# Attention kernel on one core: PV four steps behind, directly behind the scores, and all probability blocks turned through DRAM

**Profiler page.** One profiled execution on the slowest core, in us unless ns is written; L12 is line 12 of the kernel. 1 busy time (PEld: TensorE's weight loads), 2 busy tenths in 40 slices (PEclk: granted clock), 3 DMA queues, 4 the chain that ended last, 5 costly groups with the idle time before them and its releaser, 6 DMA issues.

```text
span 826.0 us, 12667 instructions
## 1 busy us (share of the span) xinstructions
PE 819.4 (99%) x4198; PEld 698.1 (85%) x4198; DVE 591.0 (72%) x982; ACT 386.7 (47%) x957; POOL 264.5 (32%) x239
## 2 busy tenths in 40 slices
PE   9999999999999999999999999999999999999998
PEld 7888888888888888888888888888888888888997
DVE  6865835845857787777777777767776777688873
ACT  5643633542552355845444544454445444473221
POOL 0000000000000002955555555555555555352221
PEclk9999999999999999999999999999999999999999
DMA  8446546748976446476766666667656655750331
GB/s 307 182 153 207 171 153 212 214 153 183 225 262 190 145 159 232 142 234 187 208 204 185 183 209 204 179 192 210 205 168 203 208 169 173 236 191 1 80 113 64
DMA packets 126464, 150.67 MB, mean 182 GB/s; under 512 B 13120, under 2 KB 80576, under 8 KB 126144
## 3 DMA queue, kind: packets, MB, share of 16 engines
q1 hardware_dynamic: 126400, 149.87, 59.3%
HBM read 97.91 MB, written 51.91 MB: 181 GB/s over the span
## 4 chain that ended last, share of the span: by engine, by line
PE 98%; DMA 1%; issue 0%; SPq 0%; ACT 0%; DVEq 0%; DVE 0%
PE ps L1324 18%; PE ps L1326 18%; PE ps L1325 18%; PE ps L1466 7%; PE ps L1468 7%; PE ps L1467 7%; PE ps L1432 7%; PE ps L1377 7%; PE ps L1517 1%; PE ps L1516 1%; PE ps L1515 1%; PE ps L1562 1%; PE ps L1561 1%; PE ps L1560 1%; PE ps L1335 1%; PE ps L1333 1%
## 5 line engine op out<-in xcount | busy, mean ns | idle before, releaser
L639 ACT ACTIVATE part<-ps 128x512 f32<-128x512 f32 x138 | 82.6, 598 | 294.7 <-PE ps L1326 294.7
L545 POOL TENSOR_TENSOR probs<-probs,row_scale 128x512 f32<-128x512 f32 x64 | 67.5, 1055 | 183.0 <-DVE row_scale L1160 182.8
L545 POOL TENSOR_TENSOR bias_mask<-room,mask_neg 128x512 f32<-128x512 f32 x64 | 74.3, 1162 | 123.1 <-DMA room<-bias 123.1
L1466 PE MATMUL ps<-wo_hi,at_hi 128*128 128x512 f32 x256 | 102.4, 400 | 0.0
L790 ACT ACTIVATE probs<-probs,neg_max 128x128 f32<-128x128 f32 x256 | 99.1, 391 | 3.2 <-DVE neg_max L1143 3.1
L1468 PE MATMUL ps<-wo_hi,at_lo 128*128 128x512 f32 x256 | 100.2, 391 | 0.0
L1467 PE MATMUL ps<-wo_lo,at_hi 128*128 128x512 f32 x256 | 99.6, 389 | 0.0
L1102 DVE TENSOR_TENSOR resid<-ps,resid 128x512 f32<-128x512 f32 x128 | 84.9, 684 | 18.5 <-PE ps L1468 18.4
L1324 PE MATMUL ps<-wide_hi,kw_hi 128*128 128x512 f32 x224 | 96.5, 431 | 0.0
L1326 PE MATMUL ps<-wide_hi,kw_lo 128*128 128x512 f32 x224 | 87.9, 392 | 0.0
L1325 PE MATMUL ps<-wide_lo,kw_hi 128*128 128x512 f32 x224 | 87.5, 391 | 0.0
(11 more groups left out here) (137 smaller groups left out, 1697.5 us busy)
## 6 DMA issues: line engine op xcount, KB each, us to landing
k_room<-stage SPq DMA_DIRECT2D x64, 256.0 KB, 2.2
v_room<-stage SPq DMA_DIRECT2D x64, 256.0 KB, 2.6
room<-k_room SPq DMA_DIRECT2D x64, 256.0 KB, 2.9
room<-v_room SPq DMA_DIRECT2D x64, 256.0 KB, 3.4
turn_room<-blocks_t SPq DMA_DIRECT2D x248, 64.0 KB, 1.8
probs_t<-turn_room SPq DMA_DIRECT2D x62, 256.0 KB, 3.9
kraw<-wqk SPq DMA_DIRECT2D x30, 512.0 KB, 5.0
room<-wv SPq DMA_DIRECT2D x16, 512.0 KB, 5.9
```

Source lines behind the costliest of these rows:

```text
L545: return nc.gpsimd.tensor_tensor(o, a, b, op)
L639: return nc.scalar.activation(o, i, ACT.Copy)
L1466: pe.matmul(ps_o[i][:, :], ah, wh, start=(h == 0), stop=False)
```

**Old kernel.**

- time, median of 3: 826.65 us (826.61 to 827.2)
- profiled execution, its own time: 827.87 us
- its span: 826.0 us
- TensorE busy: 819.4 us, 99%
- VectorE busy: 591.0 us, 72%
- ScalarE busy: 386.7 us, 47%
- GpSimd busy: 264.5 us, 32%
- granted TensorE clock: 0.999
- chain that ended last: PE 98%, DMA 1%
- waits of TensorE that the profile names: 1.1, 1.0, 1.0 and 0.4 us, once each

**Reference program.**

```python
# attention: x after layer norm and RMS norm, ctx is the other sequence
h_q = (x @ w_q.T).reshape(b, lq, H, DH)      # b=8, lq=lk=128, H=32, DH=128
h_k = (ctx @ w_k.T).reshape(b, lk, H, DH)
h_v = (ctx @ w_v.T).reshape(b, lk, H, DH)
score = jnp.einsum('bqhd,bkhd->bhqk', h_q, h_k) + position_bias[None]
score = softmax(where(m, score, -inf))       # over k
attn = jnp.einsum('bhqk,bkhd->bqhd', score, h_v).reshape(b, lq, H * DH)
x = x + hidden_states + attn @ w_out.T
# ffn on the layer-normed x: W (512x512), q and k of 8 experts x 32, A and Bm of 8 x 16
result = x @ W.T + bias
w = softmax((q * k).sum(-1) / sqrt(32))
out = x + result + einsum('bse,bser,eor->bso', w, x @ A.T, Bm)
```

**Modification.** PV and the output product run one step later (LAG is 4 in place of 3). On TensorE PV stands directly behind the scores of its step, in front of both Q products. No probability block is transposed by TensorE; all 64 go through VectorE's squares and DRAM, which has four rooms for them, and a block is loaded back two steps behind its own. All PV products use one bank. The tail, VectorE's sum of one Q cell (c22_sum) and the last transpose of u stand at other places in their lists. Some loads are split or issued earlier, which is left out here.

```diff
-LAG = 3
-
-HEAD_TURNS = 3
-TAIL_TURNS = BLOCKS - 5
+LAG = 4
+ROOMS = 4
...
-        turn_room = nc.dram_tensor("turn_room", (2, P, HALF * P), F32, kind="Internal").ap()
+        turn_room = nc.dram_tensor("turn_room", (ROOMS, P, HALF * P), F32, kind="Internal").ap()
...
-        def by_pe(s):
-            return s < HEAD_TURNS or s >= TAIL_TURNS
...
         def room_turns(s):
 
-            return (s - HEAD_TURNS - (s - HEAD_TURNS) % 2) // 2 + 1
-
-        def pv_bank(s):
-
-            return {1: ps_o[1], BLOCKS - 3: ps[3]}.get(s, ps_pv)
-
-        def turn_bank(s):
-            return ps_o[s % 2] if s < HEAD_TURNS else (ps[0], ps[2])[(s - TAIL_TURNS) % 2]
+            return s // 2 + 1
...
-            def store_squares(parity):
-                rows = turn_room[parity].rearrange("(k c) (q f) -> c k q f", c=SQUARE, f=P)
+            def store_squares(s):
+                rows = turn_room[s % ROOMS].rearrange("(k c) (q f) -> c k q f", c=SQUARE, f=P)
                 for q in range(P // SQUARE):
-                    sp.dma_start(rows[:, :, q, :], blocks_t[SQUARE * q:SQUARE * (q + 1), parity, :].rearrange(
-                        "p (k f) -> p k f", f=P)).then_inc(blocks_out, 16)
+                    sp.dma_start(rows[:, :, q, :], blocks_t[SQUARE * q:SQUARE * (q + 1), s % 2, :].rearrange(
+                        "p (k f) -> p k f", f=P)).then_inc(blocks_out[s % 2], 16)
 
             def store_blocks(s):
-                sp.wait_ge(blocks_turned, s - HEAD_TURNS + 1)
-                if room_turns(s) > 1:
-                    sp.wait_ge(probs_turned[s % 2], 16 * (room_turns(s) - 1))
-                store_squares(s % 2)
+                sp.wait_ge(blocks_turned, s + 1)
+                if s >= ROOMS:
+                    sp.wait_ge(probs_turned[s % 2], 16 * room_turns(s - ROOMS))
+                store_squares(s)
 
             def turn_y(b):
                 sp.wait_ge(blocks_turned, y_trip(b))
                 sp.wait_ge(probs_turned[b % 2], 16 * (y_load(b) - 1))
-                store_squares(b % 2)
-                sp.wait_ge(blocks_out, 64 * y_trip(b))
+                store_squares(b)
+                sp.wait_ge(blocks_out[b % 2], 64 * y_load(b))
 
                 sp.wait_ge(pv_done, BLOCKS)
                 if b >= FIRST_ROOM_Y + 2:
                     sp.wait_ge(yt_lo, b - 1)
-                sp.dma_start(probs_t[:, b % 2, :], turn_room[b % 2]).then_inc(probs_turned[b % 2], 16)
+                sp.dma_start(probs_t[:, b % 2, :], turn_room[b % ROOMS]).then_inc(probs_turned[b % 2], 16)
 
             def load_turned(s):
-                sp.wait_ge(blocks_out, 64 * (s - HEAD_TURNS + 1))
-                sp.wait_ge(pv_done, s - 1)
-                sp.dma_start(probs_t[:, s % 2, :], turn_room[s % 2]).then_inc(probs_turned[s % 2], 16)
+                sp.wait_ge(blocks_out[s % 2], 64 * room_turns(s))
+                if s >= 2:
+                    sp.wait_ge(pv_done, s - 1)
+                sp.dma_start(probs_t[:, s % 2, :], turn_room[s % ROOMS]).then_inc(probs_turned[s % 2], 16)
 
             for s in range(BLOCKS):
                 g, j = s // NB, s % NB
-                if s > 0 and not by_pe(s - 1):
+                if s > 0:
                     store_blocks(s - 1)
...
-                if LAG <= s < BLOCKS - 1:
-                    sp.wait_ge(pv_done, s - 2)
-                    load_v(s + 1)
-                if s > 0 and not by_pe(s - 1):
-                    load_turned(s - 1)
+                if s >= LAG:
+                    sp.wait_ge(pv_done, s - LAG + 1)
+                    load_v(s)
+                if s >= 2:
+                    load_turned(s - 2)
...
+            load_turned(BLOCKS - 2)
+            store_blocks(BLOCKS - 1)
+            load_turned(BLOCKS - 1)
...
-            def probs_out(s):
-                act.wait_ge(pt_done, pe_turns(s))
-                if s >= 2:
-                    act.wait_ge(pv_done, s - 1)
-                copy(probs_t[:, s % 2, :], turn_bank(s)[:, :]).then_inc(pt_copied, 1)
-
...
-                    probs_out(0)
                 if n < UNITS:
                     (t1_copy, u2_copy, u3_copy, c21_copy)[j](n)
-                if s in (3, 4):
-                    probs_out(s - 2)
                 if s >= LAG:
                     at_high(s - LAG)
                 exponentials(s)
-            probs_out(BLOCKS - 2)
-            at_high(BLOCKS - 3)
-            at_high(BLOCKS - 2)
-            probs_out(BLOCKS - 1)
-            at_high(BLOCKS - 1)
+            for s in range(BLOCKS - LAG, BLOCKS):
+                at_high(s)
...
-                sub(at_lo[:, head, ts], pv_bank(s)[:, :], at_hi[:, head, ts]).then_inc(at_lo_done, 1)
+                sub(at_lo[:, head, ts], ps_pv[:, :], at_hi[:, head, ts]).then_inc(at_lo_done, 1)
...
             def turn_blocks(s):
                 dve.wait_ge(probs_ready, s + 1)
-                if s >= HEAD_TURNS + 2:
-                    dve.wait_ge(blocks_out, 64 * (s - HEAD_TURNS - 1))
+                if s >= 2:
+                    dve.wait_ge(blocks_out[s % 2], 64 * (room_turns(s) - 1))
...
-                if j == 3 and n < UNITS:
-                    c22_sum(n)
                 if s >= LAG + 3:
                     add_output(s - LAG - 3)
                 dve.wait_ge(scores_done, s + 1)
                 dve.wait_ge(bm_ready, s + 1)
-                if s >= 2 and by_pe(s - 2):
-                    dve.wait_ge(pt_done, pe_turns(s - 2))
                 nc.vector.tensor_tensor(probs[:, s % 2], ps_s[s % 2][:, :].rearrange("p (b k) -> p b k", b=HALF),
                                         bias_mask[:, s % 2], ALU.add).then_inc(scores_read, 1)
                 dve.wait_ge(scores_read, s + 1)
                 nc.vector.tensor_reduce(neg_max[:, s % 2, :], probs[:, s % 2], AX_X, ALU.max,
                                         negate=True).then_inc(max_done, 1)
-                if s > 0 and not by_pe(s - 1):
+                if j == 2 and n < UNITS:
+                    c22_sum(n)
+                if s > 0:
                     turn_blocks(s - 1)
...
-                if s == BLOCKS - 1:
-                    add_output(BLOCKS - 6, (0,))
...
 
-            add_output(BLOCKS - 6, (1,))
+            add_output(BLOCKS - LAG - 3)
+            turn_blocks(BLOCKS - 1)
+            at_low(BLOCKS - 4)
+            add_output(BLOCKS - 6)
             at_low(BLOCKS - 3)
             add_output(BLOCKS - 5)
             dve.wait_ge(fka_hi_done, 1)
             sub(fka_lo[:, :, E * DK:KA], fa_raw, fka_hi[:, :, E * DK:KA]).then_inc(fka_lo_done, 1)
+            add_output(BLOCKS - 4)
...
                 if b == 0:
                     add_output(BLOCKS - 1)
+                if b == B - 1:
+                    u_low(b)
                 if b > 0:
                     result(b - 1)
-            u_low(B - 1)
             for part in range(2):
...
@@ -1414,44 +1392,20 @@
 
             def probs_v(s):
                 pe.wait_ge(v_in_sem[s % 4], 16 * (s // 4 + 1))
-                if by_pe(s):
-                    pe.wait_ge(pt_copied, pe_turns(s))
-                else:
-                    pe.wait_ge(probs_turned[s % 2], 16 * room_turns(s))
-                if s in (2, BLOCKS - 2):
-
-                    pe.wait_ge(at_lo_done, s - 1)
-                elif s == BLOCKS - 3:
-                    pe.wait_ge(c12_out, upto(UNITS - 1))
-                elif s > 2:
+                pe.wait_ge(probs_turned[s % 2], 16 * room_turns(s))
+                if s > 0:
                     pe.wait_ge(at_lo_done, s)
                 turned = probs_t[:, s % 2, :].rearrange("p (c b q) -> p c b q", c=P // SQUARE, b=HALF)
                 for i in range(HALF):
                     ts = slice(P * i, P * (i + 1))
-                    rows = probs_t[:, s % 2, ts] if by_pe(s) else turned[:, :, i, :]
-                    m = pe.matmul(pv_bank(s)[:, ts], v_in[:, s % 4, ts], rows, start=True, stop=True)
+                    m = pe.matmul(ps_pv[:, ts], v_in[:, s % 4, ts], turned[:, :, i, :], start=True, stop=True)
                 m.then_inc(pv_done, 1)
-
-            def turn_probs(s):
-                pe.wait_ge(probs_ready, s + 1)
-                if s < 2:
-                    pe.wait_ge(c21_out, upto(Q0 - 1))
-                    pe.wait_ge(c12_out, upto(Q0 - 1))
-                elif s == 2:
-                    pe.wait_ge(pt_copied, 1)
-                elif s < TAIL_TURNS + 2:
-                    pe.wait_ge(c21_out, upto(UNITS - 1))
-                    pe.wait_ge(c11_out, upto(UNITS - 1))
-                else:
-                    pe.wait_ge(pt_copied, pe_turns(s) - 2)
-                for i in range(HALF):
-                    m = pe.transpose(turn_bank(s)[:, P * i:P * (i + 1)], probs[:, s % 2, i, :], ident[:, :])
-                m.then_inc(pt_done, 1)
 
             def output(p, halves=(0, 1)):
                 g = p // NB
                 if p == 0:
-                    pe.wait_ge(pt_copied, HEAD_TURNS)
+                    pe.wait_ge(c21_out, upto(Q0 - 1))
```

(87 more changed lines are left out.)

**Predicted.** TensorE, busy 99% of the span, was taken to bound the kernel. From 826.65 us, 3.9 us of removed work and 1.2 us of new waits gave 823.9 us, range 822.3 to 826.8.

**Effect.** Slower: a run takes 1.0% more time than it did.

The changed kernel takes 835.16 us (median of 6 runs, 833.55 to 837.26), the kernel before 827.03 us beside it. The ratio is 1.0102, 95% interval 1.0092 to 1.0112: slower by 1.0%, where a gain of 0.3% was forecast. The measured time lies above the range (822.3 to 826.8).

A forecast was written before the change was run, and what follows sets the result against it.

The forecast's parts named there:

- eight turns at 0.44 us: Attention loop, TensorE: eight turned blocks of four transposes no longer run there, 0.44 us each, 3.5 us saved.
- PV directly behind the scores gives nothing: TensorE's steps: PV alone costs 0.90 us in all, next to another short group 0.89, so no gain.
- The transpose of u, put earlier: Last stage: u's transpose ahead of three matmuls hides a wait of 0.37 us, about 0.4 us saved.
- The longer way through DRAM: Turned blocks' way through DRAM: it has four steps and costs nothing.
- New waits of 0.5 us at the head and 0.7 at the tail: Head and tail: full VectorE and, at the head, GpSimd make TensorE wait 0.5 and 0.7 us, both estimates.
- The strongest way to the other side: Head's backlog and tail's VectorE each stall TensorE by 3 us, giving 828.7 us; slower had chance 0.11.

The follow-up runs named there:

- both edits of the loads: The changed kernel with turned blocks 0 to 2 loaded ahead of the next store and f_w, f_wq, f_a, f_bm loaded as before: 833.83 us, ratio 1.0072.

**Why the prediction was wrong.**

The main cause: the load that brings a turned block back stands too late in the list of SyncE, the engine that issues the loads. The changed kernel issues the load of block s-2 in step s, as the last of the step, behind the four stores of block s-1 (which wait until VectorE has turned that block) and the loads of k, v and, in some steps, wo, bias or weights. PV asks for the block two steps later, directly behind the scores. In the steady steps of 5.9 to 7.3 us that is enough. At the head, with steps of 2.3 to 4.6 us, and at the tail, with 4.6 us, it is not. In the changed kernel the load of block 0 goes out at 338.48 us, 0.1 us before its PV could run (338.59), and TensorE stands for 2.85 us.

The proof is one move in two kernels. With all blocks through DRAM and the weights loaded as in the kernel before, the kernel took 836.53 us with this load last in its step and 829.25 us with it first; the ratios to the kernel before are 1.0114 (1.0093 to 1.0134) and 1.0029 (1.0018 to 1.0040). With TensorE turning eight blocks again and the weights' loads restored too, the same move took it from 834.95 to 828.86 us. No other single edit of the changed kernel gained more than 1.1 us.

Point by point:

- *TensorE bounds the kernel, and eight turns at 0.44 us are 3.5 us of it.* Right: the spans differ by 6.5 us lost at the head, 6.4 us lost at the tail and 3.5 us gained. But the saving is only worth its price where nothing new is waited for. With the load first, the kernel without TensorE's turns took 829.25 us and the one with them 828.86: no gain is seen. In its profile the one without them waits 3.1 us for the single PV bank, and the step with this wait takes 9.40 us in place of 4.55.
- *PV directly behind the scores gives nothing.* It gave 0.7 us on TensorE: 360.53 us from the scores of step 8 to those of step 60, against 361.22. The prediction's own figures, 0.90 and 0.89 us for a step, say about as much over 60 steps, and it wrote nothing. Left out was also what it costs, as its operands are asked for 1.4 us earlier: moved alone in the kernel before, it made it 1.8 us slower (828.55 us), with PV waiting 1.70 us at one place near the tail.
- *The transpose of u, put earlier, hides a wait of 0.37 us.* The wait went, but from the first transposes of y to the end both kernels take the same (67.11 and 67.15 us), as an output product now waits 0.54 us for VectorE.
- *The longer way through DRAM has four steps and costs nothing.* This is the step that failed. Four steps is the distance of the products, not the time between load and use, which is two steps as before. The blocks in SBUF still have two buffers, so from block 2 on a block's load must wait for PV of the block two before it, which runs in the very step that issues the load; the two more rooms in DRAM and the added step only lengthen the wait in DRAM. What counts is the time from that load's issue to PV: 0.1 us at block 0 and, with TensorE's turns back, 0.8 us at block 3. With the load first in the step, block 3 went out 5.9 us ahead of its PV and no block was waited for. The term that the prediction put at nothing was worth the 6.1 and 7.3 us that this one move gave back.
- *New waits of 0.5 us at the head and 0.7 at the tail, from VectorE and GpSimd that are full.* The loss measured there is 6.5 and 6.4 us. The places were right and the size was off by ten, because the reason was another. At the head two loads of turned blocks made the waits of 2.85 and 2.33 us. VectorE had a part in it through SyncE's list, as the store in front of the load waits for its turn, and it came up by itself only when the loads were made early: PV of block 1 then waited 3.12 us until VectorE had read the PV bank. At the tail the changed kernel's output product waits 2.7 us in four times for VectorE's adding of the product before. Most of that is not VectorE's five additional turns: with the same turns, the weights loaded as before and the turned block's load first, 0.8 us of it is left, near the 0.7 us that was forecast.
- *The strongest way to the other side: 3 us of stall at each end, 828.7 us.* The places were named, but half the size. The drop of the granted clock was not in the sum: behind the waits at the head, matmuls started 0.43 us apart in place of 0.23 for about 3 us, twice, which is 3.1 us of the loss.

At the tail of the changed kernel itself the late loads are those of the weights. It splits the load of f_w over four steps, and its last quarter goes out in the step before its use; ScalarE stands 4.42 us for it and 2.59 us for f_a, and PV's bank is read late behind it. Loading the weights as before took these waits away and gained nothing, since the same bytes then stood ahead of turned block 58, whose PV waited 3.50 us. With the turned blocks' loads put first as well, the loss at the tail fell from 6.2 to 2.4 us by the profiles. Where a list is short of time, moving one load moves the wait.

Left open: the load was put first only together with the old weights' loads, not in the changed kernel with its own. And with the load first both kernels are still 0.2 to 0.3% slower than the kernel before. The one with TensorE's turns back has no wait for a block left; its profile names 0.95, 0.27 and 0.54 us of waits for VectorE at the tail, where the lists of both engines have a new order, and no run takes that order back.

**What to carry to other kernels.**

When a product is put a step further behind, count the time from the issue of each of its operands' loads to its use, at the shortest steps (head and tail), and not the steps between the products. The number of buffers in SBUF sets the earliest issue, and the place in the issuing engine's list sets the real one, with every wait that stands ahead of it in that list. Put the load that the bounding engine waits for first in its step, ahead of stores and of prefetches that are needed several steps later; here that was worth 6 to 7 us of 835. Removing work from the bounding engine at the head shortens its steps (the third from 2.72 to 2.27 us here) and leaves less time between a load and its use; before doing it, look what each of its operands has in hand.

**What the runs showed of the hardware.**

- A wait on TensorE was often followed by a drop of the granted clock to 1.2 GHz, and its length alone did not decide it. The clock fell behind 2.33 and 2.85 us in the changed kernel (0.51 from 354.6 to 358.0 us and 0.58 from 341.6 to 345.0 us), behind 2.84 us with TensorE's turns back (0.60 from 357.7 to 362.0 us) and behind 3.12 us with the first three loads early (0.50 from 345.8 to 352.0 us). It stayed at 1.00 behind 2.25 us with PV behind the first Q product, and behind 3.11 and 3.21 us with both edits of the loads. The kernel before, whose longest wait behind its first 30 us was 1.0 us, shows 1.00 through the loop.
- So one and the same wait has several prices. The step with the wait of 3.1 us for the single PV bank took 7.89 us where the clock stayed up, and 9.40 and 10.76 us in two other kernels where it fell; without a wait such a step takes 4.55 us.
- A turned block also lands sooner when its load stands first: its median from issue to landing was 4.2 us with the load last in the step and TensorE's turns restored, and 2.9 us with it first. The Trainium skill, "DMA: Bandwidth & Descriptors", section "Two DMAs through the same engine are not ordered", says that within one queue of one DMA engine descriptors start in order. The two medians agree with a load that queues behind the transfers ahead of it, though no run here splits queueing from transfer.
- VectorE's row_scale, an operation on 128x4 elements, takes 0.16 us, and took 2.14 us where it started during an operation of 3.36 us of GpSimd (with the first three loads early): 340.46 + 2.14 is 342.60, and GpSimd's ends at 342.57. The Trainium skill, "GPSIMD Engine Reference", section "Specifications", names contention for the SBUF interfaces that GpSimd shares with VectorE when a VectorE instruction has two SBUF inputs. row_scale is such an instruction, and the trace agrees.
- The changed kernel scatters more than the kernel before: 833.55 to 837.26 us against 826.61 to 827.23 in the same comparison. With both edits of the loads the fastest of four executions had a mean granted clock of 1.000 (830.77 us) and the other three 0.994 to 0.996 (832.97 to 834.77 us). That the clock makes the scatter was not tested.
